# Value and output weights of the second attention multiplied once on the chip

**Profile.** One profiled execution on the slowest core, in us unless ns is written; L12 is line 12 of the kernel. 1 busy time (PEld: TensorE's weight loads), 2 busy tenths in 40 slices (PEclk: granted clock), 3 DMA queues, 4 the chain that ended last, 5 costly groups with the idle time before them and its releaser, 6 DMA issues.

```text
span 977.1 us, 15921 instructions
## 1 busy us (share of the span) xinstructions
PE 897.9 (92%) x5956; PEld 717.3 (73%) x5956; DVE 533.4 (55%) x1009; ACT 451.8 (46%) x780; POOL 442.0 (45%) x500
## 2 busy tenths in 40 slices
PE   5587778799999999999999999999999999989996
PEld 4454557577767788787666888887776888978885
DVE  4873554477553755666643646766553646653332
ACT  5356223256656444444545444354555443434442
POOL 3323150236758593523436373423345453345654
PEclk9689798899999999999999999999999999999999
DMA  7000010055555442446434521336434422368884
GB/s 245 1 2 1 22 33 1 33 146 193 182 163 175 144 144 70 165 113 193 126 120 139 153 76 65 119 81 195 129 127 118 135 73 79 117 174 260 247 240 120
DMA packets 55276, 120.14 MB, mean 123 GB/s; under 512 B 5600, under 2 KB 14560, under 8 KB 55200
## 3 DMA queue, kind: packets, MB, share of 16 engines
q1 hardware_dynamic: 55200, 119.13, 39.9%
HBM read 96.63 MB, written 22.41 MB: 122 GB/s over the span
## 4 chain that ended last, share of the span: by engine, by line
PE 73%; DVE 12%; POOL 6%; ACT 4%; DMA 3%; issue 2%; POOLq 0%; DVEq 0%; SPq 0%; ACTq 0%
PE ps L1356 21%; PE ps L1096 12%; PE ps L1370 11%; PE ps L1240 5%; PE ps L1104 5%; PE ps L1202 4%; PE ps L1188 3%; PE ps L1169 3%; PE ps L1303 3%; DVE negm L788 2%; PE ps L1250 2%; DVE xn L696 2%; POOL rx L666 2%; POOL ys L659 1%; DMA w<-w_split 1%
## 5 line engine op out<-in xcount | busy, mean ns | idle before, releaser
L1356 PE MATMUL ps<-xe,w 128*128 128x512 f32 x1152 | 298.8, 401 | 2.3 <-POOL w L627 1.3
L1356 PEld LDWEIGHTS ps<-xe,w 128*128 128x128 f32 x1152 | 206.5, 188 | 50.9 <-issue 4.7
L659 POOL TENSOR_TENSOR ys<-rx,ys 128x512 fp32r<-128x512 f32 x96 | 124.1, 1293 | 146.7 <-ACT ys L1073 146.3
L1370 PE MATMUL ps<-w,ys 128*128 128x256 f32 x1152 | 158.1, 287 | 7.3 <-DMA w<-w_split 3.7
L1370 PEld LDWEIGHTS ps<-w,ys 128*128 128x128 f32 x1152 | 146.2, 190 | 17.8 <-DMA w<-w_split 6.9
L788 DVE TENSOR_REDUCE negm<-ps 128x2 f32<-128x256 f32 (+3 forms) x128 | 102.8, 820 | 78.2 <-PE ps L1177 77.8
L666 POOL TENSOR_TENSOR rx<-gx,routing 128x512 f32<-128x512 f32 x88 | 114.3, 1299 | 25.8 <-POOL ys L659 13.7
L617 POOL TENSOR_SCALAR_AFFINE_SELECT pt<-pt 128x256 f32<-128x256 f32 x128 | 54.8, 432 | 152.8 <-ACT pt L999 151.8
L999 ACT ACTIVATE pt<-ps 128x1024 f32<-128x1024 f32 (+3 forms) x128 | 87.4, 707 | 76.0 <-PE ps L1188 76.0
L908 DVE SCALAR_TENSOR_TENSOR rx<-tx,rx 128x512 f32<-128x512 f32 x88 | 64.9, 737 | 97.1 <-POOL rx L666 84.1
L1066 ACT ACTIVATE hx<-ps 128x512 f32<-128x512 f32 x88 | 52.3, 595 | 76.7 <-PE ps L1356 76.5
(11 more groups left out here) (155 smaller groups left out, 1278.3 us busy)
## 6 DMA issues: line engine op xcount, KB each, us to landing
w<-w_split SPq DMA_DIRECT2D x72, 512.0 KB, 4.7
routing<-routing_kept SPq DMA_DIRECT2D x88, 256.0 KB
w<-w_split SPq DMA_DIRECT2D x72, 256.0 KB, 3.5
w_split<-w SPq DMA_DIRECT2D x24, 512.0 KB, 4.3
raw<-w_in SPq DMA_DIRECT2D x24, 256.0 KB, 3.1
w_split<-w SPq DMA_DIRECT2D x24, 256.0 KB, 3.7
raw<-w_in SPq DMA_DIRECT2D x24, 128.0 KB, 3.6
xin<-x_in SPq DMA_DIRECT2D x4, 512.0 KB, 3.8
```

What stands on the lines that cost most here:

```text
L659: pool.tensor_tensor(ys[:, n % 2, 1], rx[:], ys[:, n % 2, 0].bitcast(F32), ALU.subtract)\
L1356: mm = pe.matmul(ps[:, (U_BANK, G_BANK)[k]], w13[:, n % R13, 4 * l + 2 * k + kh], xe[:, b % 2, q, kh], start=i == 0, stop=i == len(terms) - 1)
L1370: mm = pe.matmul(by_tokens(SUM_BANK + j // 2)[:, j % 2], ys[:, n % 2, l, P * j:P * (j + 1)], w2[:, n % R2, q], start=c == 0 and i == 0 and ...
```

**Starting point.**

| | before |
|---|---|
| median of 3 runs, us | 982.03 (981.69 to 983.52) |
| profiled execution, us | 978.87 |
| span of the trace, us | 977.1 |
| TensorE matmul (PE) busy | 897.9 us, 92% |
| TensorE weight load (PEld) busy | 717.3 us, 73% |
| VectorE (DVE) busy | 533.4 us, 55% |
| ScalarE (ACT) busy | 451.8 us, 46% |
| GpSimd (POOL) busy | 442.0 us, 45% |
| mean granted TensorE clock | 0.973 of full |
| share of the chain that ended last: PE / DVE / POOL / ACT / DMA | 73 / 12 / 6 / 4 / 3% |

**Task.**

```python
qkv = jnp.einsum('bsh,oh->bso', hidden_states, w_qkv) + b_qkv
q, k, v = jnp.split(qkv, 3, axis=-1)
scores = jnp.einsum('bqh,bkh->bqk', q, k) / scaling
probs = jax.nn.softmax(scores, axis=-1)
context = jnp.einsum('bqk,bkh->bqh', probs, v)
out = jnp.einsum('bsh,oh->bso', context, w_out) + b_out
```

**Modification.** The value weights come from the host untransposed. A new event "vo", once, behind ("st", 0, 5, 0), late in the first attention of b = 0, multiplies them by the output weights (12 matmuls of 128x256) and writes the product, split in two parts, over the value weights. "v1" then makes values that have already gone through the output weights. "ctx" is gone, with its two ScalarE copies and two VectorE subtractions for each b. "out1" multiplies the probabilities by these values with token rows as the output: 48 matmuls of 128x256 in place of 24.

```diff
@@ -119,7 +119,6 @@
     add("ri", b)
     for g in range(2):
         add("tp", b, g)
-    add("ctx", b)
     add("out1", b)
     add("ln", b, 3)
     add("turn", b, 3)
@@ -145,6 +144,7 @@
              ("tkq", 0, 1): [("wsplit", 3), ("wsplit", 4)],
              ("s", 0, 1, 0): [("abs", 2)],
              ("s", 0, 2, 0): [("tern", 2)],
+             ("st", 0, 5, 0): [("vo",)],
              ("x2", 0): [("ering",)]}
     for e in layer_events(0):
         out.append(e)
@@ -173,19 +173,19 @@
          2, 0, 1, 1, 1, 0, 1, 1, 1, 0, 0, 0, 0, 2, 0, 2, 0, 0, 1, 0, 2, 0, 2, 0, 0, 3, 0, 0, 2, 0, 1, 0, 1, 0, 1, 0,
          2, 0, 1, 0, 0, 1, 0, 1, 0, 0, 2, 0, 0, 1, 0, 0, 1, 0, 2, 1, 0, 1, 2, 0, 0, 0, 1, 0, 2, 0, 1, 3, 1, 3, 2, 4,
          0, 0, 0, 0, 0, 0, 1, 0, 0, 0, 0, 0, 1, 0, 3, 0, 0, 1, 0, 2, 0, 0, 1, 1, 2, 2, 2, 0, 1, 0, 0, 1, 0, 0, 1, 1,
-         1, 0, 5, 2, 0, 0, 2),
+         1, 5, 2, 0, 0, 2),
...
@@ -213,13 +213,13 @@
     return {
...
-        "w13s": (0, 1, 0, 1), "w2s": (0, 1, 0, 1), "ering": (0, 0, 0, 0), "cb": (1, 0, 1, 2),
+        "w13s": (0, 1, 0, 1), "w2s": (0, 1, 0, 1), "ering": (0, 0, 0, 0), "cb": (1, 0, 1, 2), "vo": (1, 1, 1, 0),
...
-        "ctx": (2, 2, 2, 0), "out1": (2, 0, 12, 0), "logits": (1, 1, 0, 0), "tl": (1, 0, 0, 0),
+        "out1": (2, 0, 12, 0), "logits": (1, 1, 0, 0), "tl": (1, 0, 0, 0),
         "route": (0, 0, 9 + 2 * TJ, 0), "tp2": (1, 1, 0, 0), "out": (0, 0, 2, 0),
     }[kind]
 
@@ -252,7 +252,7 @@
 
...
-        "ctx": (2, 2), "out1": (0, 4), "logits": (1, 0), "tp2": (1, 0), "cb": (0, 1)}
+        "vo": (1, 1), "out1": (0, 4), "logits": (1, 0), "tp2": (1, 0), "cb": (0, 1)}
 
 
 def slots():
@@ -264,7 +264,7 @@
         if kind not in READ and kind not in ("down", "tl"):
             continue
         accumulating = ("down", e[1], 0) if len(e) > 1 else None
-        alone = kind in ("tern", "cb") or e[1] == 0 and kind not in ("logits", "tl", "tp2")
+        alone = kind in ("tern", "cb", "vo") or e[1] == 0 and kind not in ("logits", "tl", "tp2")
         ways = 4 if alone else 2
         if kind == "down" and e[2] > 0:
             slot[e] = slot[accumulating]
@@ -838,6 +838,10 @@
                     dve.wait_ge(bias_loaded, 64)
                     dve.wait_ge(l_psum, value(PE, e))
                     dve.tensor_tensor(bo[:], ps[:, bank_of(e), 0:D], bo[:], ALU.add).then_inc(l_vector, 1)
+                elif kind == "vo":
+                    dve.wait_ge(l_scalar, value(SC, e))
+                    dve.tensor_tensor(wq1[:, 1, :, 2 * D:], by_tokens(bank_of(e)), wq1[:, 0, :, 2 * D:].bitcast(F32), ALU.subtract)\
+                        .then_inc(l_vector, 1)
                 elif kind == "x2":
                     b = e[1]
                     bank, rows = bank_of(("down", b, 0)), xres[:, b % 2]
@@ -880,11 +884,6 @@
                         dve.wait_ge(l_scalar, value(SC, e, c + 1))
                         dve.tensor_tensor(ptr[:, 1][at], by_tokens(bank_of(e) + c), ptr[:, 0][at].bitcast(F32),
                                           ALU.subtract).then_inc(l_vector, 1)
-                elif kind == "ctx":
-                    for g in range(2):
-                        dve.wait_ge(l_scalar, value(SC, e, g + 1))
-                        dve.tensor_tensor(xt[:, 1, :, half(g)], by_tokens(bank_of(e) + g),
-                                          xt[:, 0, :, half(g)].bitcast(F32), ALU.subtract).then_inc(l_vector, 1)
                 elif kind == "out1":
                     b = e[1]
                     bank, rows = bank_of(e), xres[:, b % 2]
@@ -1015,6 +1014,9 @@
                     b, m = e[1:]
                     act.wait_ge(l_vector, value(VE, ("up", b, m)))
                     act.activation(hs[:, 0, m], hid[:, m % 2], ACT.Copy).then_inc(l_scalar, 1)
+                elif kind == "vo":
+                    act.wait_ge(l_psum, value(PE, e))
+                    act.activation(wq1[:, 0, :, 2 * D:], by_tokens(bank_of(e)), ACT.Copy).then_inc(l_scalar, 1)
                 elif kind == "qk1":
                     b, i = e[1:]
                     if b == 0 and i == 0:
@@ -1043,10 +1045,6 @@
                     for c in range(2):
                         act.activation(ptr[:, 0, 2 * c:2 * c + 2, half(g)], by_tokens(bank_of(e) + c), ACT.Copy)\
                             .then_inc(l_scalar, 1)
-                elif kind == "ctx":
-                    for g in range(2):
-                        act.wait_ge(l_psum, value(PE, e, g + 1))
-                        act.activation(xt[:, 0, :, half(g)], by_tokens(bank_of(e) + g), ACT.Copy).then_inc(l_scalar, 1)
                 elif kind == "logits":
                     act.wait_ge(l_psum, value(PE, e))
                     act.activation(elog[0:NE], ps[0:NE, bank_of(e)], ACT.Exp, scale=-1.0).then_inc(l_scalar, 1)
@@ -1251,6 +1249,14 @@
                                            tdown[:, m], start=m == 0 and part == 0 and j % 2 == 0,
                                            stop=m == FM - 1 and part == 1, skip_group_check=True)
                     mm.then_inc(l_psum, 1)
+                elif kind == "vo":
+                    free(e)
+                    for n in (2, 3):
+                        pe.wait_ge(l_pool, value(GP, ("wsplit", n)))
+                    for c in range(KH):
+                        mm = product(by_tokens(bank_of(e))[:, c], lambda part, kh: wq1[:, part, kh, 2 * D + P * c:2 * D + P * (c + 1)],
+                                     lambda part, kh: wo1s[:, part, kh])
+                    mm.then_inc(l_psum, 1)
                 elif kind == "cb":
                     free(e)
                     pe.wait_ge(l_pool, value(GP, e))
@@ -1269,9 +1275,10 @@
                                 lambda part, kh: xt[:, part, kh]).then_inc(l_psum, 1)
                 elif kind == "v1":
                     free(e)
+                    if e[1] == 0:
+                        pe.wait_ge(l_vector, value(VE, ("vo",)))
                     for j in range(TJ):
-                        mm = product(by_tokens(bank_of(e) + j // 2)[:, j % 2], tile_of(xt, j),
-                                     lambda part, kh: wq1[:, part, kh, 2 * D:3 * D])
+                        mm = product(by_tokens(bank_of(e) + j // 2)[:, j % 2], tile_of(xt, j), lambda part, kh: wq1[:, part, kh, 2 * D:])
                         if j % 2:
                             mm.then_inc(l_psum, 1)
                 elif kind == "s1":
@@ -1291,26 +1298,17 @@
                             mm = pe.transpose(by_tokens(bank_of(e) + i // 2)[:, i % 2, P * (j % 2):P * (j % 2 + 1)],
                                               p1[:, j, P * i:P * (i + 1)], ident[:])
                     mm.then_inc(l_psum, 1)
-                elif kind == "ctx":
-                    b = e[1]
-                    free(e)
-                    pe.wait_ge(l_vector, value(VE, ("v1", b)))
-                    for g in range(2):
-                        pe.wait_ge(l_vector, value(VE, ("tp", b, g)))
-                        for hh in range(KH):
-                            for i in range(TJ):
-                                for l, r in ((0, 0), (1, 0), (0, 1)):
-                                    mm = pe.matmul(by_tokens(bank_of(e) + g)[:, hh], v1[:, l, i, P * hh:P * (hh + 1)],
-                                                   ptr[:, r, i, half(g)], start=i == 0 and l == 0 and r == 0,
-                                                   stop=i == TJ - 1 and r == 1)
-                        mm.then_inc(l_psum, 1)
                 elif kind == "out1":
                     b = e[1]
                     free(e)
+                    pe.wait_ge(l_vector, value(VE, ("v1", b)))
                     for j in range(TJ):
                         if j % 2 == 0:
-                            pe.wait_ge(l_vector, value(VE, ("ctx", b), j // 2 + 1))
-                        mm = product(by_tokens(bank_of(e) + j // 2)[:, j % 2], tile_of(xt, j), lambda part, kh: wo1s[:, part, kh])
+                            pe.wait_ge(l_vector, value(VE, ("tp", b, j // 2)))
+                        terms = [(l, r, i) for i in range(TJ) for l, r in ((0, 0), (1, 0), (0, 1))]
+                        for n, (l, r, i) in enumerate(terms):
+                            mm = pe.matmul(by_tokens(bank_of(e) + j // 2)[:, j % 2], ptr[:, r, i, P * j:P * (j + 1)], v1[:, l, i],
+                                           start=n == 0, stop=n == len(terms) - 1)
                         if j % 2:
                             mm.then_inc(l_psum, 1)
                 elif kind == "logits":
@@ -1405,7 +1403,7 @@
         "w_up": a["L0_ffn_W_up"].T,
         "w_gate": a["L0_ffn_W_gate"].T,
         "w_down": a["L0_ffn_W_down"].T,
-        "wqkv1": wqkv1.T,
+        "wqkv1": np.concatenate([wqkv1[0:2 * D].T, wqkv1[2 * D:3 * D]], 1),
         "bqk1": bqkv1[0:2 * D].reshape(4, P).T,
         "bv1": bqkv1[2 * D:3 * D].reshape(2, P).T,
         "wo1": a["L1_attn_w_out"].T,
```

(18 more changed lines are left out.)

**Outcome.** Run time went down by 0.96%.

| | before | after |
|---|---|---|
| median, us | 982.5 (980.59 to 987.66, 6 runs) | 973.78 (970.13 to 977.88, 6 runs) |
| profiled execution, us | 978.87 | 973.89 |
| span of the trace, us | 977.1 | 972.2 |
| mean granted TensorE clock | 0.973 | 0.965 |

The ratio is 0.9904, 95% interval 0.9877 to 0.993: 8.7 us by the medians, 0.9% faster. The two profiled executions are only 5.0 us apart, so what belongs to the change has to be sorted from what differs between any two executions.

A forecast was written before the change was run, and what follows sets the result against it. The prediction took TensorE to bound the kernel where the change acts. It took 12.4 us off (4 x 3.1) and charged 2 us for vo: 10.4 us net, 971.6 us, with a range of 967.5 to 975.5.

The forecast's parts named there:

- each sequence gives 3.1 us, 12.4 in all: In ctx and out1: 24 of 72 TensorE matmuls go, 3.1 us in each of four sequences, 12.4 us off.
- the copies and subtractions of the context were in TensorE's shadow, except for 0.19 us for each sequence: Context's ScalarE and VectorE work: hidden behind TensorE except a 0.19 us weight-load wait, already in the 3.1 us.
- the product of the weights costs 2 us: vo in b = 0: 12 matmuls at 0.12 us, 1.5 us, charged 2 us as its copy and subtraction delay others.
- full clock in the row before: Stretch of 60 to 90 us before the change: full clock with similar pauses already in it, so the clock rival got little weight.
- no wait in v1: At v1, some 60 us behind vo: the product gives no wait there.
- The rival, slower by the clock: Stretch of 60 to 90 us: clock at 0.60, 25.5 us of matmuls become 42, end near 988.6 us; slower: chance 0.03.

**Why the prediction was right in its direction and its time, and where a term was short.**

I forecast 971.6 us (967.5 to 975.5); 973.78 was measured, 8.7 us under before (ratio 0.9904, 0.9877 to 0.993, or 6.9 to 12.1 us) where 10.4 were forecast. By the times alone the 10.4 could still stand; that one term was short is read from the traces.

**The cause of the gain** is the 24 matmuls of 128x256 fewer in each of the four sequences, on a TensorE that sets the end there. Shown from both sides: with the change made but the product of the weights left out, the kernel took 969.79 us, 13.2 under before; with 24 matmuls put back into each output product, the context's copies and subtractions still gone, it took 983.89 us, and the gain was gone (ratio to before 1.0007, 0.9991 to 1.0023).

**Step: each sequence gives 3.1 us, 12.4 in all.** It held. The first traces of both kernels show 3.1 and 3.2 us from one sequence's product to the next one's (the second traces 3.0 and 2.1), and in the kernel without the weights' product the last output product ends 12.65 us earlier. The 48 matmuls cost 5.84 us in either form at full clock. The reading behind it was that the chain goes through both products without a pause and that the next matmuls stood ready.

**Step: the copies and subtractions of the context were in TensorE's shadow, except for 0.19 us for each sequence.** It held: putting back only matmuls took the whole gain back, and 72 matmuls took 8.72 us without the copies and 8.95 with them, 0.23 us for each sequence.

**Step: the product of the weights costs 2 us.** This is the term that was too small. By the medians it costs 4.0 us (973.78 against 969.79, with intervals that overlap), and the traces agree: from the transposes of the first attention's output near 80 us to the end of the first output product there are 94.3 us without it and 97.9 and 98.2 with it. Its own price in its place was sized rightly: 2.1 us with the clock up, 1.6 for its 12 matmuls and some 0.6 for the wait behind its subtraction, measured with it added alone to the kernel before. What I left out of the sum was the clock, though I had named it as the rival: the fall behind the weights' product came, in small. The matmuls behind it ran at half clock for some 3 us in four of the five traces that have the product, and lost 1.4 to 1.7 us in each of the four. Of the three traces without it two had full clock there, and the second one of the kernel before a fall a few microseconds earlier (0.50 from 83 to 86 us), so that the product alone brings the fall is likely and not shown. I took "full clock in the row before" as a property of the place; it was one of one execution. With 12.4 for the gain and 3.7 for the product (98.0, the mean of its two traces, less 94.3) the sum is 8.7 us, as measured; with an interval of 6.9 to 12.1 us and three single traces behind the 3.7, a match to the tenth is luck.

**Step: no wait in v1.** It held; in both traces of the changed kernel no matmul of the values waits for the product's subtraction, which ended near 86 and 88 us.

**The rival, slower by the clock** did not come about at its size: the stretch of 60 to 90 us had a granted clock of 0.96 and not 0.60 (1.00 in the second trace; 1.00 and 0.94 in the two of the kernel before).

**What one pair of traces would have told.** The two profiled executions are 5.0 us apart, not 8.7. The last output product ended 8.6 us earlier, and then the end of the kernel took 3.6 us more, with a wait of 4.65 us for expert weights in place of 2.37. Run again, the unchanged kernel before showed the long end (137.3 us, wait 4.96) and the changed one the short (135.1 us, wait 2.33). So one pair of traces can't give that part to the change.

**What stays open.** The product of the weights added alone to the kernel before made it 5.5 us slower (988.46 against 982.96, interval 3.3 to 8.3), with 2.7 us of it in the trace up to the last output product and the rest in an end of 140.5 us. The three traces without the product have ends of 134.2 to 137.3 us, the five with it 135.1 to 140.5. They overlap, but their means are 135.7 and 138.4 us, and whether the product, by a later arrival or another clock, makes long ends more frequent was not tried. So the price of the product is known in its place (2.1 us, and 3.3 to 3.9 with the fall of the clock) and not for the whole kernel, where the medians say 4.0 and 5.5.

**What to carry to other kernels.**

Where the chain of waits runs through two products of one engine without a pause, work taken out of it is worth its streamed price (a merged row's time over its count, 0.12 us for a matmul here), and copies in that engine's shadow are worth next to nothing (0.2 us for each sequence here). A piece added where engines wait for one another by turns costs more than its busy time: charge its matmuls, the wait behind its last step on the other engine, and a granted clock that may fall behind it. A row that shows full clock in one execution says little of the next where the engine has pauses, so put a fall of the clock into the sum in part, and take a second trace before a few microseconds at the other end of the kernel are put down to the change.

**What the runs showed of the hardware.**

The half-clock intervals move from execution to execution of one and the same kernel. In the second trace of the kernel before the clock from 83 to 86 us was 0.50; in the first it was 1.00. The first trace and then the second (length, busy PE, PEld, DVE, ACT, POOL, clock, DMA, GB/s):

```profile
83.00:86.00 3.00, 1.97 (x20) 1.03 (x20) 2.48 (x3) 2.80 (x5) 0.96 (x3) 1.00 0.03 5
```

```profile
83.00:86.00 3.00, 3.00 (x22) 1.89 (x20) 1.50 (x3) 1.68 (x3) 0.41 (x1) 0.50 0.02 5
```

Its first context product took 7.46 us in the first trace and 5.99 in the second. The Trainium skill, page "TensorE: Matmul & The Clock Gate", section "What's actually happening", has the two levels of 1.2 and 2.4 GHz and says of slow starts that they are "run-variable"; the two traces of one kernel show the same of intervals long after the start.

The longest wait of TensorE for expert weights near the end was followed by a fall of the clock in seven of the eight traces (all but the first one of the kernel before), and its length does not settle it. In the kernel before, behind a wait of 2.37 us, the 12 matmuls took 1.69 us at full clock; in the second trace of the changed kernel, behind 2.33 us, they took 2.64. In its first trace, behind 4.65 us, they took 2.93, with the clock at 0.61 from 872 to 877 us. There the wait cost its own length and about 2 us after it: 1.2 at these matmuls and 0.8 at the 12 that followed (3.67 us, elsewhere 2.91).

A matmul of 128x256 in fp32r costs 5.84/48 = 0.122 us in a stream at full clock. The Trainium skill, the same page, section "Back-to-back issue gap", gives 262 cycles for the isolated gap of this size, from which an estimate is 0.109 us at 2.4 GHz; this case's rows, in a stream with a weight load for each matmul, are 11% above it, and the rows decide.
